# VectorE forms the sums of xn, and the norm sums, key comparisons and V's high parts change their places

### Which function is being tuned?

```python
xn = layernorm(x)
mean(h) = segment_sum(h[src], dst) / max(deg, 1)
h   = relu(xn @ W_self0 + mean(xn) @ W_neigh0 + b0)
gnn = h @ W_self1 + mean(h) @ W_neigh1 + b1
Q, K = elu(xn @ Wq + bq) + 1, elu(xn @ Wk + bk) + 1
V    = xn @ Wv + bv
Y    = Q * sum_s(K * V) / (Q * sum_s(K) + 1e-6)
mix  = gelu(Y @ Wo + bo)
x    = x + gnn + mix
x    = x + ffn(layernorm(x))        # 4-bit weights, 16-bit activations
```

### What does the change do?

The eight sums of xn go from GpSimd to VectorE, spread over units 1 to 3, and the fourth one's split goes to unit 4. Each pair of key comparisons moves to a later unit. In units from 5 on, the sum of squares of the next unit is multiplied behind P3 of the unit before in place of ahead of it, VectorE reads it from PSUM itself where ScalarE copied it out, and `pass_x` no longer waits for it. V's high and low parts, two writes of ScalarE and one feature step of VectorE move to later places. The first two counts of `AT` move from tiles 24 and 25 to 26 and 27.

```diff
-    CELLS_AT = {1: ((0, 0), (0, 1)), 2: ((1, 0),), 3: ((1, 1),), 4: ((2, 0),), 5: ((2, 1),), 6: ((3, 0),),
-                8: ((3, 1),), 9: ((4, 0),), 10: ((4, 1),), 12: ((5, 0),), 13: ((5, 1),)}
+    CELLS_AT = {2: ((0, 0),), 3: ((0, 1),), 4: ((1, 0),), 5: ((1, 1),), 6: ((2, 0),), 8: ((2, 1),),
+                9: ((3, 0),), 10: ((3, 1),), 12: ((4, 0),), 13: ((4, 1),), 14: ((5, 0), (5, 1))}
...
-        PART_TILE = {i: s for s, i in enumerate((24, 25, 27, 28, 30, 31, 32, 33, 34, 35))}
+        PART_TILE = {i: s for s, i in enumerate((26, 27, 28, 29, 30, 31, 32, 33, 34, 35))}
...
 # GpSimd: the eight tensor_tensor on Xf are gone, the zeroing of the counts and the scatters stay
-            pool.tensor_tensor(Xf[2][:, :, :], *both(0, 0, 0), ALU.add).then_inc(xf_ok, 1)
...
-            pool.tensor_tensor(Xf[1][:, :, :], Xf[2][:, :, :], Xf[1][:, :, :], ALU.subtract).then_inc(xf_ok, 1)
...
 # ScalarE
             def pass_x(u):
                 act.wait_ge(xn_done, done(u, "P1"))
-                act.wait_ge(sums_ok, u + 2)
...
             for u in range(PLAIN, NU):
                 t_hi(u)
+                if u == PLAIN:
+                    xs_high(3)
                 if u + 1 < NU:
                     square_unit(u + 1)
                 pass_x(u)
-                sum_out(u + 1)
-                if kind(u) == "Q":
-                    v_high(u // 4 - 1, 1)
...
                 pass_y(u)
-                if kind(u) != "V":
+                if kind(u) == "Q":
+                    v_high(u // 4 - 1, 1)
+                elif kind(u) != "V":
                     y_out(u)
...
 # TensorE
                 elif name == "P5":
                     pe.wait_ge(w_free, u)
+                    pe.wait_ge(sum_read, u + 2)
...
-                elif name == "P2":
-                    pe.wait_ge(sum_read, u + 2)
...
             for u in range(PLAIN, NU):
                 product(u, "P1")
+                if u > PLAIN:
+                    product(u - 1, "P3")
+                else:
+                    pe.wait_ge(w_free, PLAIN)
                 sums(u + 1)
                 if u > PLAIN:
-                    product(u - 1, "P3")
                     product(u - 1, "P4")
...
 # VectorE
+            def xf(j, in0, in1, op):
+                sums_of_xn[0] += 1
+                dve.tensor_tensor(Xf[j][:, :, :], in0, in1, op).then_inc(xf_ok, 1)
+                dve.wait_ge(xf_ok, sums_of_xn[0])
...
             for u in range(1, PLAIN):
+                if u == 1:
+                    xf(0, *both(0, HN), ALU.add)
+                    xf(1, *both(HK, HN), ALU.add)
                 if kind(u) == "S":
                     value_plain(u - 1, 3)
-                if u == 1:
-                    cells(0, 0)
+                prepare_scale(u + 1)
                 if kind(u) in "KV":
                     feature(u - 1, 0)
-                prepare_scale(u + 1)
...
+                if u == 1:
+                    xf(2, *both(0, 0), ALU.add)
+                    xf(1, Xf[1][:, :, :], Xf[0][:, :, :], ALU.subtract)
+                    xf(0, Xf[2][:, :, :], Xf[0][:, :, :], ALU.subtract)
+                elif u == 2:
+                    xf(2, Xf[1][:, :, :], Xf[2][:, :, :], ALU.add)
+                    xs_low(0)
+                    xs_low(1)
...
                 if kind(u) == "V":
                     value_plain(u, 2)
+                    dve.wait_ge(xs_lo, 2)
+                    xf(1, *both(HK, 0), ALU.add)
                 if kind(u) == "S":
                     t_sums(PLAIN)
                     v_low(u // 4, 0)
+                    xf(1, Xf[2][:, :, :], Xf[1][:, :, :], ALU.subtract)
```

More of the change, by code:

```diff
@@ L142, in build @@
             (RD, RD + 10048, RC + 30720, RG))]
-        Xf = [sb(f"Xf{j}", [P, HK, HN], F32, RB + 10016 * j) for j in range(3)]
+        Xf = [sb(f"Xf{j}", [P, HK, HN], F32, RB + 10048 * j) for j in range(3)]
         Qs = sb("Qs", [P, 2, N], F32, RE)
@@ L379, in sum_of @@
         def sum_of(u):
-            b = BY if u <= PLAIN else BX
+            b = BY if u <= PLAIN else BW
             return ps[:, b * 512:b * 512 + 1]
         def w_sums_of(w):
-            return ps[:, BX * 512 + 8:BX * 512 + 8 + KC] if w == 0 else bank(7)[:, 32 + KC * w:32 + KC * (w + 1)]
+            return ps[:, BW * 512 + 8:BW * 512 + 8 + KC] if w == 0 else bank(7)[:, 32 + KC * w:32 + KC * (w + 1)]
         XW = (Wq, Wk, Wv, Ws0)
@@ L824, in sum_out @@
                 act.wait_ge(sums_ok, u + 1)
[L825 to L828, removed]
+                act.activation(sct[:, col(u):col(u) + 1], sum_of(u), ACT.Copy).then_inc(sum_read, 1)
             def split_hi(to, of, u):
@@ L1076, in _ @@
                     inverse(u // 4, 0)
-                if u == 1:
+                if u == 2:
                     xs_high(0)
                     xs_high(1)
-                elif u == 2:
+                elif u == 3:
                     xs_high(2)
-                    xs_high(3)
                 if kind(u) != "V":
@@ L1098, in _ @@
                 pass_x(u)
-                sum_out(u + 1)
-                if kind(u) == "Q":
-                    v_high(u // 4 - 1, 1)
-                elif kind(u) == "S":
+                if kind(u) == "S":
                     inverse(u // 4, 0)
@@ L1113, in _ @@
                     feature(u - 1, 0)
-                if kind(u) == "S":
-                    v_high(u // 4, 0)
                 if kind(u) != "V":
                     x_out(u)
+                if kind(u) == "Q":
+                    y_out(u)
                 if u + 1 < NU:
                     a_hi(u + 1)
+                if kind(u) != "V":
+                    p5_out(u)
                 if kind(u) in "KV":
@@ L1122, in _ @@
                 if kind(u) == "S":
+                    v_high(u // 4, 0)
                     inverse(u // 4, 1)
-                if kind(u) != "V":
-                    p5_out(u)
                 if u in NORM_AT:
@@ L1621, in prepare_scale @@
                 tmp = sct[:, of:of + n]
-                if u < 2:
+                if u < 2 or u > PLAIN:
                     dve.wait_ge(sums_ok, u + 1)
-                    dve.tensor_scalar(tmp, bank(3)[:, 0:1] if u == 0 else bank(7)[:, 0:3], 1e-30, None,
-                                      ALU.max).then_inc(sum_read, 1)
+                    dve.tensor_scalar(tmp, bank(3)[:, 0:1] if u == 0 else bank(7)[:, 0:3] if u == 1 else sum_of(u),
+                                      1e-30, None, ALU.max).then_inc(sum_read, 1)
                     dve.wait_ge(sum_read, u + 1)
@@ L1682, in b22_lo, with both @@
                 split_lo("c", chunk_of(u, 1)[:, 1:2, :], None, u)
+            def both(k0, a):
+                return (xnT[:, k0:k0 + HK, q, a:a + HN] for q in range(2))
+            sums_of_xn = [0]
+            def xf(j, in0, in1, op):
+                sums_of_xn[0] += 1
+                dve.tensor_tensor(Xf[j][:, :, :], in0, in1, op).then_inc(xf_ok, 1)
+                dve.wait_ge(xf_ok, sums_of_xn[0])
             def xs_low(n):
@@ L1799, in w_in @@
                 dve.wait_ge(xn_done, done(u, "P3"))
+                dve.wait_ge(sums_ok, min(u + 3, NU + 1))
                 dve.wait_ge(y_free, u + 1)
@@ L1889, in weight_scale @@
                 if w == WO_:
+                    dve.wait_ge(sums_ok, NU + 1)
+                    dve.tensor_reduce(sv[:, TMP2:TMP2 + 1], w_sums_of(w), AX.X, ALU.add).then_inc(sum_read, 1)
                     dve.wait_ge(sum_read, NU + 1)
-                    steps(dve.tensor_reduce(sv[:, TMP2:TMP2 + 1], mw[:, WO_, :], AX.X, ALU.add))
                 else:
@@ L1999, in _ @@
                     plain_lo(u + 1, 1)
+                if u == 1:
[6 more added lines that the diff above has]
+                    xs_low(1)
                 if kind(u) == "S":
                     inverse(u // 4, 0)
[L2002 to L2007, removed]
+                compare(u)
+                if u == 3:
                     xs_low(2)
-                    xs_low(3)
-                else:
-                    compare(u)
                 if kind(u) == "V":
                     value_plain(u, 2)
+                    dve.wait_ge(xs_lo, 2)
+                    xf(1, *both(HK, 0), ALU.add)
                 if kind(u) == "S":
@@ L2031, in _ @@
                     weight_scale(WO_)
-                if kind(u) == "Q":
-                    v_low(u // 4 - 1, 1)
                 if kind(u) == "S":
@@ L2040, in _ @@
                 b22_lo(u)
+                if kind(u) == "Q":
+                    v_low(u // 4 - 1, 1)
                 if kind(u) == "S":
                     inverse(u // 4, 0)
-                if kind(u) in "KV":
+                if kind(u) == "V":
                     feature(u - 1, 0)
+                if u == PLAIN:
+                    xs_low(3)
                 if u + 1 < NU:
@@ L2050, in _ @@
                     t_sums(u + 1)
+                if kind(u) == "K":
+                    feature(u - 1, 0)
                 if kind(u) in "KV":
```

### What does the profiler show before the change?

The page is one execution under the profiler, slowest core; times in us unless marked ns, Lnnn a source line. Parts: engine busy times, 40 slices in busy tenths (PEclk is TensorE's granted clock), DMA queues, the critical chain, the costliest instruction groups (busy, mean ns, idle before and its releaser), DMA issues.

```text
span 1243.5 us, 16554 instructions
## 1 busy us (share of the span) xinstructions
PE 1143.8 (92%) x6767; PEld 675.0 (54%) x6767; DVE 740.8 (60%) x1357; ACT 472.2 (38%) x563; POOL 431.2 (35%) x234
## 2 busy tenths in 40 slices
PE   4849989989889995999999999999999999989978
PEld 3637756657657663444444455444444445569944
DVE  7767786775776574563336754574655336573763
ACT  5435666666664744332421112222210002242540
POOL 1644767785677771167776000000000000000000
PEclk9969989999999997999998999999999999999989
DMA  9612354335433323953545123523130061000005
GB/s 257 242 61 93 53 135 94 52 60 144 94 52 77 60 45 120 362 133 53 124 122 166 59 75 113 175 83 121 66 119 17 35 116 37 1 1 1 1 1 165
DMA packets 156158, 117.70 MB, mean 95 GB/s; under 512 B 93401, under 2 KB 132569, under 8 KB 155058
## 3 DMA queue, kind: packets, MB, share of 16 engines
q1 hardware_dynamic: 86744, 103.41, 26.5%
q0 software_dynamic: 69024, 13.07, 8.2%
q10 hardware_dynamic: 314, 0.16, 0.0%
HBM read 90.13 MB, written 21.41 MB: 90 GB/s over the span
## 4 chain that ended last, share of the span: by engine, by line
PE 44%; DVE 6%; DMA 6%; issue 4%; POOL 2%; ACT 2%; SPq 0%; POOLq 0%; ACTq 0%; DVEq 0%
PE ps L1436 19%; PE ps L1468 7%; PE ps L1542 6%; PE ps L1502 6%; DMA at_scratch<-copies,cell 5%; PE ps L1572 3%; POOL at_scratch L729 2%; PE ps L1355 2%; DMA bo_b<-in_L_mix_bo_dram 1%; DVE dinvb L1776 1%; DVE AT L1728 1%; PE ps L1489 1%; DVE key_b L1709 0%; DMA parts<-at_scratch 0%; DVE hb L1918 0%
## 5 line engine op out<-in xcount | busy, mean ns | idle before, releaser
L729 POOL DMA_INDIRECT at_scratch<-copies,cell x160 | 339.8, 2123 | 171.4 <-DMA at_scratch<-copies,cell 69.2
L1436 PE MATMUL ps<-hb,hT 128*128 128x512 f16 x960 | 207.7, 379 | 1.3 <-DVE hT L2140 1.3
L1355 PE MATMUL ps<-XS,whl 128*128 128x313 f16 (+1 forms) x1152 | 172.7, 310 | 9.0 <-ACT Kb L899 4.2
L1436 PEld LDWEIGHTS ps<-hb,hT 128*128 128x128 f16 x960 | 93.9, 98 | 114.4 <-DVE hT L2140 1.8
L1355 PEld LDWEIGHTS ps<-XS,whl 128*128 128x128 f16 x1152 | 116.8, 102 | 58.5 <-issue 9.5
L1355 PE MATMUL ps<-xnT,whl 128*128 128x313 f16 x864 | 125.7, 302 | 12.5 <-DVE Kb L1794 8.4
L1314 PE MATMUL ps<-xnT,whl 128*128 128x313 f16 (+1 forms) x768 | 107.1, 300 | 22.1 <-DVE whl L1650 18.0
L1355 PEld LDWEIGHTS ps<-xnT,whl 128*128 128x128 f16 x864 | 85.2, 99 | 47.7 <-DVE Kb L1794 8.7
L1436 PE MATMUL ps<-hb,xnT 128*128 128x512 f16 x480 | 107.0, 386 | 3.3 <-DVE P L2106 3.3
L689 POOL PARTITION_ALL_REDUCE ag_fw<-am_fw x9 | 3.2, 354 | 294.9 <-DVE am_fw L1934 294.9
L1436 PE MATMUL ps<-hb,VT 128*128 128x512 f16 x480 | 103.9, 379 | 0.0
(11 more groups left out here) (287 smaller groups left out, 1530.7 us busy)
## 6 DMA issues: line engine op xcount, KB each, us to landing
raw<-in_L_gnn_W_neigh_dram SPq DMA_DIRECT2D x32, 512.0 KB, 4.7
raw<-in_L_gnn_W_self_dram SPq DMA_DIRECT2D x24, 512.0 KB, 4.7
key_b<-key_scratch SPq DMA_DIRECT2D x8, 1250.0 KB, 8.0
parts<-at_scratch POOLq DMA_DIRECT2D x20, 312.5 KB, 4.4
at_scratch<-zeros POOLq DMA_DIRECT2D x6, 1020.0 KB, 11.0
s_scratch<-Kb SPq DMA_DIRECT2D x8, 625.0 KB, 4.7
x_all<-in_x_dram SPq DMA_DIRECT2D x9, 512.0 KB
x_acc<-in_x_dram SPq DMA_DIRECT2D x9, 512.0 KB
```

The costliest lines, as they stand in the source:

```text
L729: pool.indirect_dma_start(out=at_scr[c % 2][:, :], out_offset=bass.IndirectOffsetOnAxis(ap=cell[:, c:c + 1], axis=0), in_=copies[:, c:c + ...
L1355: mm = pe.matmul(half_of(b)[:, a:c], whl[:, q, wp, k, :], moving(x_op, k, ap, a, c), start=start, stop=(k == HK - 1 and wp == 1), skip_gro ...
L1436: mm = pe.matmul(half_bank(i), stationary[:, vslot(k) if n < 2 else k, ap, t * TP:t * TP + P], hb[:, n % 2, k, wp, :], start=(k == 0 and w ...
```

### How fast was the old version?

| | before |
|---|---|
| median of three runs | 1240.03 us |
| the profiled execution: its time, its span | 1245.28 us, 1243.5 us |
| mean granted TensorE clock | 0.967 |
| TensorE busy | 1143.8 us (92%) |
| VectorE busy | 740.8 us (60%) |
| ScalarE busy | 472.2 us (38%) |
| GpSimd busy | 431.2 us (35%) |
| TensorE busy from 60 to 100 us | 22.04 of 40.00 us, clock 0.74 |
| TensorE busy from 160 to 495 us | 295.21 of 335.00 us, clock 0.94 |
| TensorE busy from 495 to 640 us | 145.00 of 145.00 us, clock 1.00 |

### Did it help?

The edit hardly moved the run time (-0.37%).

The changed kernel takes 1237.22 us (median of 20 runs, 1232.56 to 1240.77); the kernel before, in 20 runs on the same chips, 1241.13 us (1233.91 to 1247.64). The ratio is 0.9963, 95% interval 0.9946 to 0.998: 4 us came of a change from which I expected 26.

What follows compares the result with a forecast made beforehand. TensorE, busy for 92% of the span, was taken as the bound, with gains only where it idles: 14.5 + 2.5 + 12 + 2 - 5 = 26 us off 1240 us gives 1214 us, range 1204 to 1226.

Steps and rivals of the forecast that it cites:

- The start of unit 1: TensorE's 17.96 us idle for the first split weights: 14.5 us come back, plus 2.5 us from a higher clock.
- The sums of squares: TensorE's 18.3 us of waits in eight of them, nearly all covered behind P3 save in unit 4: 12 us saved.
- The 5 us that I charged for VectorE's added work: Eight sums of about 2.75 us each, 22 us on VectorE over units 1 to 3, partly in idle time: 5 us lost.
- Net ahead of the Wo product: Gains at unit 1's start and in the sums of squares, less the charge for VectorE's added sums: 24 us.
- The counts' later tiles save 2 us: In the W_neigh0 products TensorE stalls 3.3 us while VectorE waits for the counts; later tiles save about 2 us.
- The scatters start some 20 us later: GpSimd's scatters begin some 20 us later, mostly absorbed by its idle time before the last two pairs of comparisons.
- The strongest way to the other side: Later scatters reach the aggregation, sums delay unit 4's operands: 35 us of new waits, about 1249 us; chance of slower 0.03.

### Why was the prediction wrong: the pause of the scatters was not spare time?

The time was forecast at 1214 us, range 1204 to 1226, and is 1237.22 us. The main cause: the counts of edges come from 160 scatters that GpSimd issues one after another, they must all have landed before the aggregation, and their last one starts only 4.6 us earlier (628.3 against 632.9 us), though TensorE gained 35.9 us. The change let them begin 15.0 us later, and the scatters themselves, pause taken off, took 31.4 us longer. With the key comparisons put back in their old units and nothing else, the scatters began at 96.5 us in place of 139.0 us and the same kernel took 1210.63 us (0.9717 of the kernel before, against 0.9963 for the whole change): the later comparisons cost 0.0246 of 1241 us, 30.5 us, or 26.6 us as the difference of the two medians; in the profiles the aggregation began 25.9 us earlier.

- **The start of unit 1, 14.5 us of idle time and 2.5 us of clock: right, and somewhat small.** TensorE's wait of 17.96 us vanished whole: I had left 3.5 us for the small steps ahead of it, and they now end before TensorE is through with unit 0. The 48 matmuls behind the wait took 9.16 us; 192 now take 25.90 us, some 6.5 us for 48. Unit 4 begins 21.3 us earlier (159.0 to 137.7 us).
- **The sums of squares, 12 us: right for the units from 5 on, missed in unit 4.** The waits for squares fell by 6.8 us in all, from 18.3 to 11.5 us. In the units behind unit 4 they fell from 15.0 to 0.8 us. In unit 4 the wait grew from 3.3 to 10.6 us. ScalarE's split of the fourth sum stands ahead of the squares there and waited 2.96 us for the sum itself, which VectorE finished at 147.4 us; the squares ended at 151.5 us. The 5 us that I charged for VectorE's added work fall 2.3 us short of that growth of 7.3 us.
- **Net ahead of the Wo product, 24 us: in fact 35.9 us.** To the 21.3 us ahead of unit 4 come the 6.8 us for squares and 7.6 us of TensorE's own busy time from unit 4 to the Wo product (292.0 to 284.4 us for the same matmuls), for which I had no term. What TensorE gained was more than I counted, and it doesn't show in the time.
- **The counts' later tiles save 2 us: wrong.** The wait in the W_neigh0 product went from 3.3 to 23.6 us, and that for the degrees from 2.2 to 12.0 us; together 30 us.
- **"The scatters start some 20 us later, yet GpSimd idled before the last two pairs of comparisons, so most of that is absorbed": the step that failed.** They started 15.0 us later. The pause was real, 51.0 us long, and it vanished. But it was not spare time. It was ended by the comparisons behind the Wo product's first tiles, so it shrank by the 35.9 us by which TensorE came earlier. The rest, 15.1 us, just covered the later start of 15.0 us. At the old pace the counts would have come some 36 us earlier; but nothing was left for a slower pace, which I had put at nothing without a reason. The row of scatters, now running through the start of the Wo product in place of pausing there, was 31.4 us slower (the twenty scatters there 78.8 us against 51.6 us, the first hundred 10.9 us more, the last forty 6.7 us less).

The strongest way to the other side that I named was that the later start reaches the aggregation and the sums push unit 4's operands late, 35 us of new waits in all. That is close to what came: 30.1 us of new waits around the W_neigh0 product and 7.3 us in unit 4. But the gains against it were larger than I had counted, so the kernel came out level. I gave that way a chance of 3% as one to a slower kernel, and did not take it for the limit of the gain.

Three runs bear the cause out. With an eighth of the scatters left out the changed kernel took 1200.08 us; of the waits of 23.6 and 12.0 us, 0 and 2.2 us were left, so it was the counts that held TensorE there. With the squares' part alone the kernel took 1228.10 us (0.9861 of the kernel before, against 0.9963 for the whole change), though its Wo product began 14.4 us later; its scatters began 14.8 us earlier. With the sums of xn and the later comparisons alone it took 1248.71 us: TensorE came 15.0 us earlier to the Wo product, the counts 4.6 us later to the aggregation, which began 4.8 us later.

What stays open is why the scatters run slower where the Wo product begins. In that stretch, 455 to 509 us, the DMA engines are busy for 0.92 of their time with the loads of x, keys and weights, and 12 scatters are issued in 54 us. They land late: the median from issue to landing is 7.1 us there and 3.7 us from 510 to 570 us, where the DMA engines are 0.29 busy; GpSimd's own instruction has a median of 1.99 us in both. In the kernel before, most of that stretch fell into GpSimd's pause. Spreading six of the loads over the product left the stretch as full (0.91), and the time was no better (0.998 of the kernel before), so it shows neither that the loads delay the landings nor that they don't.

### What carries over to other kernels?

Where two chains meet, a gain on one is worth only the slack of the other: find the join (here the aggregation), write down for either chain when it begins, how long it runs and what it waits for, and do the sum for both. A pause in the second chain that is ended by the first one is no reserve; it shrinks with every microsecond that the first one gains. Nor does a chain that gives up its pause keep its pace: look at what it will run beside in that stretch. If a serial row of small transfers is the second chain, start it as early as its inputs allow, ahead of the work that the change is about.

### What did the runs show of the hardware?

- A small step of VectorE can be held by GpSimd's element-wise work: the scale step on 128 x 3 numbers took 5.29 us beside one of GpSimd's sums of 5.47 us, and 0.17 us without them. The Trainium skill, "SBUF — State Buffer", section "SBUF: two separate sides", says that the port pair the two engines share is an exclusive lock for the whole of an instruction. The trace agrees: GpSimd's sum ended at 66.31 us and the step of VectorE at 66.33 us.
- One instruction of VectorE can be held through several of GpSimd's: the add of the first counts took 11.95 us while six adds of GpSimd ran for 13.82 us, some 2.3 us each. The next such add took 0.80 us, with no add of GpSimd beside it, and the one after it 8.15 us beside four more. That delay lies on the chain from the scatters to the aggregation, in the kernel before too (10.93 us).
- A scatter has no fixed pace. Twenty took 52 to 68 us in most stretches and 76.5 to 80.9 us around the start of the Wo product, where in the changed kernel the DMA engines were 0.92 busy. The landing is what lengthens, from a median of 3.7 to 7.1 us, with GpSimd's own instruction at a median of 1.99 us.
